# SiLU as one activation, constants and weights set up in another order, the causal mask inside the decay's matmul, and the scorer beside the cumulative sums

**Profile.** The page is one execution under the profiler, slowest core; times in us unless marked ns, Lnnn a source line. Parts: engine busy times, 40 slices in busy tenths (PEclk is TensorE's granted clock), DMA queues, the critical chain, the costliest instruction groups (busy, mean ns, idle before and its releaser), DMA issues.

```text
span 396.6 us, 8748 instructions
## 1 busy us (share of the span) xinstructions
PE 351.7 (89%) x2616; PEld 248.5 (63%) x2616; DVE 305.4 (77%) x839; ACT 243.0 (61%) x659; POOL 291.2 (73%) x786
## 2 busy tenths in 40 slices
PE   1367989898999999999999999999999999999995
PEld 1235665666676767676666766667676767566673
DVE  2784878697979788797969897688979696797643
ACT  2323666577767577667657676667667576655542
POOL 4975858675868879787878879686878878754463
PEclk9999999899999989999989999899999999899999
DMA  5200000000000100100010100001000000000001
GB/s 112 70 0 17 1 16 0 17 1 17 0 16 3 28 2 1 29 3 27 2 29 2 29 2 13 18 2 30 2 16 2 15 2 15 2 14 2 14 16 41
DMA packets 14759, 6.22 MB, mean 16 GB/s; under 512 B 4180, under 2 KB 14712, under 8 KB 14712
## 3 DMA queue, kind: packets, MB, share of 16 engines
q1 hardware_dynamic: 12648, 5.64, 5.1%
q10 hardware_dynamic: 2064, 0.02, 0.3%
HBM read 3.36 MB, written 2.10 MB: 14 GB/s over the span
## 4 chain that ended last, share of the span: by engine, by line
POOL 35%; PE 26%; DVE 18%; issue 13%; ACT 5%; DMA 1%; POOLq 0%; DVEq 0%; ACTq 0%
DVE acc L1078 6%; POOL sp L1403 3%; POOL sp L1402 3%; POOL base L1443 3%; POOL dtx L1380 2%; PE bank L607 2%; POOL fin L1459 2%; ACT h_hi L794 2%; PE bank L478 2%; DVE h_lo L1105 2%; POOL sqs L1426 2%; POOL lnw L1359 2%; POOL lt L1363 2%; POOL obuf L1463 2%; PE bank L537 2%
## 5 line engine op out<-in xcount | busy, mean ns | idle before, releaser
L1078 DVE SCALAR_TENSOR_TENSOR acc<-bank,cw,acc 128x253 f32<-128x253 f32 (+2 forms) x192 | 78.4, 471 | 0.9 <-ACT acc L765 0.9
L537 PE MATMUL bank<-h_hi,k 128*128 128x256 f16 x256 | 59.7, 274 | 0.0
L538 PE MATMUL bank<-h_lo,k 128*128 128x256 f16 x256 | 59.4, 273 | 0.0
L1105 DVE SCALAR_TENSOR_TENSOR h_lo<-bank,h_hi 128x512 f16<-128x512 f32 x64 | 44.0, 688 | 18.5 <-ACT h_hi L794 17.7
L1113 DVE TENSOR_TENSOR mix<-decay,bank 128x512 f32<-128x512 f32 x48 | 31.3, 680 | 15.4 <-ACT decay L800 15.4
L794 ACT ACTIVATE h_hi<-bank 128x512 f16<-128x512 f32 x64 | 37.8, 593 | 6.7 <-PE bank L538 4.9
L800 ACT ACTIVATE decay<-bank 128x512 f32<-128x512 f32 x48 | 29.0, 605 | 17.9 <-PE bank L453 17.9
L537 PEld LDWEIGHTS bank<-h_hi,k 128*128 128x128 f16 x256 | 25.8, 101 | 12.4 <-issue 10.2
L765 ACT ACTIVATE acc<-bank,cb_sb,cw 128x256 f32<-128x256 f32 x64 | 31.1, 575 | 1.8 <-PE bank L401 1.8
L1403 POOL TENSOR_TENSOR sp<-sp 128x8 f32<-128x8 f32 x112 | 24.4, 218 | 8.8
L1402 POOL TENSOR_TENSOR sp<-sp,nums 128x8 f32<-128x8 f32 x112 | 23.8, 213 | 8.8
(11 more groups left out here) (230 smaller groups left out, 1131.5 us busy)
## 6 DMA issues: line engine op xcount, KB each, us to landing
xall<-in_L_attn_x SPq DMA_DIRECT2D x16, 128.0 KB, 2.3
out<-obuf SPq DMA_DIRECT2D x16, 128.0 KB, 1.9
seg_r<-parts SPq DMA_DIRECT2D x48, 2.0 KB
inw_ld<-in_L_attn_in_w SPq DMA_DIRECT2D x1, 384.0 KB
k_ld<-in_L_ffn_k SPq DMA_DIRECT2D x1, 256.0 KB, 3.1
seg_l<-parts SPq DMA_DIRECT2D x16, 6.0 KB
outw_ld<-in_L_attn_out_w SPq DMA_DIRECT2D x1, 128.0 KB, 4.2
gatew_ld<-in_L_attn_gate_w SPq DMA_DIRECT2D x1, 128.0 KB, 3.9
```

What stands on the lines that cost most here:

```text
L537: mm(o, k1_16[:, k, m * P:(m + 1) * P], h1_hi[:, k, :], start=k == 0, stop=False)
L538: last = mm(o, k1_16[:, k, m * P:(m + 1) * P], h1_lo[:, k, :], start=False, stop=k == FB - 1)
L1078: v.scalar_tensor_tensor(acc[:, c, late:], src[:, i * T:(i + 1) * T - late], cw[:, c, k:k + 1], acc[:, c, late:], ALU.mult, ALU.add).then_ ...
L1105: v.scalar_tensor_tensor(lo[:, c, :], F[half][:, :].rearrange("p (c t) -> p c t", c=2), 0.0, hi[:, c, :], ALU.max, ALU.subtract).then_inc( ...
```

**Timings so far.**

- time, median of 3: 397.55 us (397.08 to 404.68)
- profiled execution, its own time: 398.32 us
- its span: 396.6 us
- PE busy: 351.7 us (89%)
- DVE busy: 305.4 us (77%)
- POOL busy: 291.2 us (73%)
- ACT busy: 243.0 us (61%)
- mean granted TensorE clock: 0.977
- chain that ended last: POOL 35%, PE 26%, DVE 18%, issue 13%, ACT 5%

**Reference program.**

```python
xn = layernorm(x)                                  # x: 16 x 256 x 128
# s: residual + memory layer; g: silu of a three-layer MLP with +-1 weights (256 -> 512 -> 512 -> 128)
zxbcdt = rmsnorm(xn) @ in_w.T                      # z 256, xBC 512, dt 4 heads
xBC = silu(causal_conv4(xBC) + conv_b);  dt = softplus(dt + dt_bias)
h_t = h_{t-1} * exp(dt_t * A) + dt_t * x_t (x) B_t ;  y_t = h_t . C_t + D * x_t
y = rmsnorm(y * silu(z), gnorm_w) @ out_w.T
scores = sigmoid(relu(y @ scorer_w1.T) @ scorer_w2.T)
# up to 50 best tokens are pooled; attention of y over the pool, a gate, and the residual
return x + s * g
```

**Change tried.** The edits go together:

- **SiLU.** ScalarE's own Silu replaces the pair of tanh and product for both halves of the convolution and for z; the VectorE operations go. The factors of 1/2 and 1/8 go too, and with them one GpSimd operation of a step. The gate of z gets two buffers.
- **Order in a step.** The transposes of the normalised input and the projection of dt come earlier on TensorE, the attention's transposes and copies move into the next step, and the attention's exp moves behind the last hidden layer on ScalarE, so that the three Silu calls have no Exp or Tanh between them.
- **Setup.** Constants are filled on VectorE at the start and shaped on GpSimd before the first normalisation; ScalarE takes the weights out of PSUM; the conversions of the sign weights are split and spread over the first step; the second normalisation no longer waits for the first one's stores. The statistics and factors of the normalisation have two buffers.
- **Mask.** The decay's matmul contracts 128 rows in the place of 15 on the diagonal blocks: the rows beyond the 15 carry a constant triangle, which masks all but the last 14 columns of each head. The extra mask matmul has 14 columns a head in the place of 128.
- **Scorer.** Its matmul is issued between the two matmuls of the cumulative sums, at another column position, and its result lies in other partitions.

```diff
+SEG = 3 + 3 * 4
+MASKED = 128 - SEG
...
-        mask = sb("mask", [P, HEADS, P], bf16)
+        mask = sb("mask", [P, P - 1 - MASKED], bf16)
...
-        seg_l = sb("seg_l", [3 + 3 * HEADS, T], bf16)
-        seg_r = sb("seg_r", [3 + 3 * HEADS, HEADS, T], bf16)
+        seg_l = sb("seg_l", [P, T], bf16)
+        seg_r = sb("seg_r", [P, HEADS, T], bf16)
...
+        pH = bank[7][HID:2 * HID, T:2 * T]
...
                 if has(n, -2):
-                    pe.wait_ge(S["h_ready"], n - 1)
-                mm(pC[:, :], a_sb[:, 0:HEADS], upto[:, :], start=True, stop=False)
-                mm(pC[:, P:T], a_sb[:, HEADS:2 * HEADS], upto[:, 0:P], start=False, stop=True).then_inc(S["cum_done"], 1)
+                    pe.wait_ge(S["yT_ready"], n - 1)
+                    pe.wait_ge(S["h_ready"], n - 2)
+                mm(pC[:, :], a_sb[:, 0:HEADS], upto[:, :], start=True, stop=False, tile_position=(0, 0))
+                if has(n, -2):
+                    scorer(n - 2)
+                mm(pC[:, P:T], a_sb[:, HEADS:2 * HEADS], upto[:, 0:P], start=False, stop=True,
+                   tile_position=(0, 0)).then_inc(S["cum_done"], 1)
...
-                last = mm(o, seg_l[:, s * P:(s + 1) * P], seg_r[:, :, t * P:(t + 1) * P], start=True, stop=s != t)
+                rows = P if s == t else SEG
+                last = mm(o, seg_l[0:rows, s * P:(s + 1) * P], seg_r[0:rows, :, t * P:(t + 1) * P], start=True, stop=s != t)
                 if s == t:
-                    last = mm(o, ident_bf[:, :], mask[:, :, :], start=False, stop=True)
+                    last = mm(o[:, :, MASKED:P - 1], ident_bf[:, :], mask[:, :].unsqueeze(1).broadcast_to([P, HEADS, P - 1 - MASKED]),
+                              start=False, stop=True)
                 last.then_inc(S["seg_done"], 1)
...
-                mm(bank[7][0:HID, T:2 * T], sw1T[:, :], yTall[:, b, :], start=True, stop=True).then_inc(S["h_done"], 1)
+                mm(pH, sw1T[:, :], yTall[:, b, :], start=True, stop=True, tile_position=(0, HID)).then_inc(S["h_done"], 1)
...
             conv_proj(0, 0, 1)
-            z_proj(0, 0)
             pe.wait_ge(S["weights_in"], 16 * N_W)
             transpose_weights(7, N_JOBS - 7)
-            pe.wait_ge(S["w_ev"], N_JOBS)
-            pe.wait_ge(S["consts"], N_CONSTS)
-            cum(0)
+            z_proj(0, 0)
             weight_products()
-            pe.wait_ge(S["w_ev"], N_JOBS + 5)
-            pe.wait_ge(S["w_mlp"], 4)
+
+            def first_step(b, par, half):
+                pe.wait_ge(S["consts"], N_EARLY)
+                pe.wait_ge(S["filled"], N_FILLED)
+                cum(b)
+                x_by_token(b)
+                norm_T(b + 1)
+                dt_proj(b + 1, 1 - par)
+                weight_products_2()
+                scores(b)
+                pe.wait_ge(S["w_out"], N_JOBS - 7 + 5)
+                pe.wait_ge(S["w_mlp"], 2)
+                layer1(b, par, 0)
+                layer1(b, par, 1)
+                conv_proj(b + 1, 1 - par, 0)
+                conv_proj(b + 1, 1 - par, 1)
+                pe.wait_ge(S["consts"], N_SEG)
+                segment(b, 0)
+                segment(b, 1)
+                pe.wait_ge(S["w_mlp"], 5)
+                layer2(b, 0, (0,))
+                segment(b, 2)
+                layer2(b, 0, (1,))
+                z_proj(b + 1, 1 - par)
+                layer2(b, 1, (0,))
+                recur(b, (0,))
+                cum(b + 1)
+                layer2(b, 1, (1,))
+                recur(b, (1,))
 
             def step(b, par, half):
                 x_by_token(b)
+                norm_T(b + 1)
                 if has(b, -1):
                     layer3(b - 1)
                     out_proj(b - 1)
-                norm_T(b + 1)
+                if has(b, -BLEND):
+                    attention_T(b - BLEND)
+                dt_proj(b + 1, 1 - par)
                 if has(b, -BLEND):
                     retrieve(b - BLEND)
                 if has(b, -1):
                     sum_squares(b - 1)
-                dt_proj(b + 1, 1 - par)
                 scores(b)
                 segment(b, 0)
                 layer1(b, par, 0)
@@ -648,8 +684,6 @@
                     key_T(b - PICK)
                 conv_proj(b + 1, 1 - par, 1)
                 segment(b, 1)
-                if has(b, -1):
-                    scorer(b - 1)
                 layer2(b, 0, (0,))
                 segment(b, 2)
                 layer2(b, 0, (1,))
@@ -664,8 +698,6 @@
                     pool_vectors(b - PICK)
                 recur(b, (0,))
                 layer2(b, 1, (1,))
-                if has(b, -ATTEND):
-                    attention_T(b - ATTEND)
                 recur(b, (1,))
                 if has(b, -1):
                     scorer_row(b - 1)
...
+            act.dma_start(nw_col[:, :], norm_w.rearrange("(p a) -> p a", a=1)).then_inc(S["in_w_in"], 16)
+            act.dma_start(dtw_ld[:, :], in_w[6 * P:NIN, :]).then_inc(S["in_w_in"], 16)
...
-            def conv_tanh(n, half):
+            def conv_silu(n, half):
                 act.wait_ge(S["conv_step"], 12 * n + 6 * half + 6)
-                act.wait_ge(S["xbc_ready"], 2 * n)
-                go(cth[:, 2 * half:2 * half + 2, :], acc[:, 2 * half:2 * half + 2, :], ACT.Tanh, scale=0.5).then_inc(S["cth_ready"], 1)
-
-            def z_tanh(n):
+                if half:
+                    act.wait_ge(S["g_done"], 2 * n)
+                    dst = bc[:, :, :]
+                else:
+                    if has(n, -2):
+                        act.wait_ge(S["xtok_done"], 4 * (n - 1))
+                        act.wait_ge(S["ysum_ready"], 2 * (n - 1))
+                    dst = xch[:, n % 2, :, :]
+                go(dst, acc[:, 2 * half:2 * half + 2, :], ACT.Silu).then_inc(S["xbc_ready"], 1)
+
+            def z_silu(n):
                 act.wait_ge(S["z_done"], TJ * (n + 1))
-                act.wait_ge(S["zg_ready"], n)
-                go(zth[:, :, :], pA[:, :].rearrange("p (c t) -> p c t", c=2), ACT.Tanh, scale=0.5 / WS).then_inc(S["zth_ready"], 1)
+                if has(n, -2):
+                    act.wait_ge(S["yg_ready"], n - 1)
+                go(zg[:, n % 2, :, :], pA[:, :].rearrange("p (c t) -> p c t", c=2), ACT.Silu, scale=1.0 / WS).then_inc(S["zg_ready"], 1)
...
             def step(b, par, half):
                 x_out(b)
+                xT_high(b + 1, 1 - par)
                 if has(b, -1):
                     squares(b - 1)
                     mlp_tanh(b - 1)
-                xT_high(b + 1, 1 - par)
+                if has(b, -BLEND):
+                    attention_out(b - BLEND)
                 if has(b, -PICK):
                     mean_score(b - PICK)
                 if has(b, -BLEND):
@@ -907,30 +997,29 @@
                 conv_start(b + 1, 0)
                 conv_start(b + 1, 1)
                 decay_exp(b, 1)
-                if has(b, -1):
-                    scorer_out(b - 1)
                 decay_exp(b, 2)
                 hidden_high(b, 1, 0)
                 if has(b, -PICK):
                     chosen_out(b - PICK)
-                conv_tanh(b + 1, 0)
-                z_tanh(b + 1)
+                conv_silu(b + 1, 0)
+                z_silu(b + 1)
                 cum_out(b + 1)
-                if has(b, -ATTEND):
-                    soft_exp(b - ATTEND)
+                if has(b, -1):
+                    scorer_out(b - 1)
                 if has(b, -PICK):
                     vectors_out(b - PICK)
-                conv_tanh(b + 1, 1)
+                conv_silu(b + 1, 1)
                 if has(b, 2):
                     normed(b + 2)
                 hidden_high(b, 1, 1)
                 if has(b, -ATTEND):
-                    attention_out(b - ATTEND)
+                    soft_exp(b - ATTEND)
...
+            v.memset(seg_r[:, :, :], -1.0).then_inc(S["filled"], 1)
+            v.memset(upto[:, :], 1.0).then_inc(S["filled"], 1)
+            for c, value in enumerate(NUMS.values()):
+                v.memset(nums[:, c:c + 1], value).then_inc(S["filled"], 1)
+            v.memset(mask[:, :], 0.0).then_inc(S["filled"], 1)
+            v.memset(seg_l[:, :], NEG).then_inc(S["filled"], 1)
+            dve.wait_ge(S["filled"], 4 + len(NUMS))
+            v.memset(seg_l[0:3, :], 1.0).then_inc(S["filled"], 1)
+            v.memset(ones32[:, :], 1.0).then_inc(S["filled"], 1)
             stats(0, 0, 0)
             dve.wait_ge(S["stats"], TJ)
             mean_var(0)
+            v.memset(earlier[:, :, :], EARLIER).then_inc(S["filled_late"], 1)
+            v.memset(big_row[:, :], BIG).then_inc(S["filled_late"], 1)
+            v.memset(one_row[:, :], 1.0).then_inc(S["filled_late"], 1)
+            v.memset(minus_big[:, :], -BIG).then_inc(S["filled_late"], 1)
...
-            def conv_silu(n, half):
-
-                dve.wait_ge(S["cth_ready"], 2 * n + half + 1)
-                if half:
-                    dve.wait_ge(S["g_done"], 2 * n)
-                    dst = bc[:, :, :]
```

(175 more changed lines are left out.)

140 lines of the change are left out of this document (61 added, 79 removed).

**After the run.** The edit saved 4.4% of the run time.

The changed kernel takes 379.31 us (median of 4, 378.02 to 380.39) against 397.31 us: 0.956 of the time before, 95% interval 0.9519 to 0.9601. The ratios here and in the table of the experiments leave out executions more than 1.5% above the fastest of the same kernel. The span of its profiled execution is 376.9 us, before 396.6.

A forecast was written before the change was run, and what follows sets the result against it. It took TensorE (busy 20.71 of 22.00 us in a middle step) and GpSimd's linked operations (17.92) as the bound. Its sum was 397.5 - 7 (steps) - 6 (setup) = 384.5 us, range 371 to 396.

The forecast's parts named there:

- The reason that it gave for the shorter steps: Middle step: TensorE and GpSimd have little left to give; TensorE loses about 1 us, GpSimd about 0.2, against table loads.
- This term of the sum: Setup: early constants, weights taken out on ScalarE, sign weights spread out; first step 7 us earlier, 1 given back, so 6.
- The 0.5 us a step: Middle steps: net gain expected after the table loads, 0.5 us a step, 7 us over 14 steps.
- TensorE's "1 us a step": Middle step: TensorE loses most of two 0.43 us mask matmuls and hides the scorer beside the sums, 1 us together.
- The table loads: ScalarE, each step: Silu needs another table than Exp and Tanh; two loads, 2.6 us, one eating part of 0.92 us.
- The way to the other side: Loads fall between convolution, Silu and copy of x; ScalarE sets the step, 0.9 us more, 404 us; slower by over 2%: 0.08.
- The 2.3 us taken from VectorE: Per step, two products of 0.81 us and a gate of 0.69 go; off the chain, except transposes no longer awaiting the gate.

**Why the prediction was right, and where it was off.**

It forecast 384.5 us (371 to 396) and faster; 379.3 us was measured, 18.0 less than before. Direction and range were right, and so was the larger cause, the setup. The reason that it gave for the shorter steps was wrong, and their number came out near by luck.

- **Main cause, first half: the setup.** The forecast took 7 us, 1 given back, from early constants, weights taken out on ScalarE and sign weights spread out. The copy of the first tokens started 10.5 us earlier, at 23.2 and not 33.75, and only 0.5 us was given back in the first step. This term of the sum was too small: 6 us forecast, 10.0 measured. Putting the filling and shaping of constants back on GpSimd behind the first normalisation, with nothing else undone, moved the start by 6.6 us and cost 6.5 in all. Putting the conversions of the sign weights back ahead of the first convolution moved the start by 2.7 us and cost 2.2. The remaining 1.2 us of the start, if the two add up, weren't isolated. The prediction read the constants as a delay of VectorE's second statistics, and so they were in the kernel before (there the chain of waits went from the last constant over two small operations to them, at 17.4 us). In the new kernel they would be a delay of the softplus, because the chain of the setup is two normalisations and a softplus on GpSimd from 4.7 to 20.5 us.
- **Main cause, second half: the order inside a step.** The forecast was 0.5 us a step, 7 us in all; the fourteen steps behind the first took 9.7 us less, all fifteen 9.2. With SiLU and order put back together the fifteen steps took 321.2 us, as before; with SiLU alone put back 314.3. So the order, which takes in the place of SiLU's VectorE operations, holds 6.9 us of it and SiLU 2.2; the order was not put back with SiLU kept. Mask and scorer, each put back alone, hold nothing (312.1 and 311.7 against 312.1), though with the old mask the median was 384.45 us, 5.1 more. The profiled one of those executions has its whole surplus in a last step with 17 us at half clock, and whether the mask has a part in that is open.
- **The 0.5 us a step.** An undisturbed step fell from 21.9 to 21.49 us, close to the forecast, but by other terms: with SiLU put back it took 21.63 us, with the order put back too 21.76, and the last 0.15 us to 21.91 is left for mask, scorer and what wasn't put back.
- **TensorE's "1 us a step".** The step that failed: mask and scorer were counted as 1 us a step because TensorE was busy for 20.7 of 22 us. The columns did go (a mask matmul fell from 425 to 193 ns), but in the new kernel a step took 21.46 us with either put back, and in the old order at most the 0.15 us just named is theirs. The chain of waits passes the decay's exponent only where ScalarE's order holds it. Busy time in the profile counts overlapping latencies, so it didn't show what the columns were worth.
- **The table loads.** That Silu needs another table was guessed rightly from the order of the calls: 33 loads of 1.28 us, 1 before. One of the two in a step does lie on the chain. It costs 0.13 us there, not 1.28: with Tanh in Silu's place, and so without the loads, a step took 21.36 us in place of 21.49, because then TensorE's own order (recurrence, transposes, last MLP layer, output projection, attention's transposes) holds the step. The Trainium skill (ScalarE: Activation LUTs, "What ACT_TABLE_LOAD costs") gives 1283 ns for a load and 2.66 us with a drain for a switch. The first number is that of every load here; of the drain the trace shows nothing: in a middle step the load starts 0.02 us after the activation before it, and the next one 0.01 us after the load.
- **The way to the other side**, ScalarE setting the step at 0.9 us more, didn't come: ScalarE does set it, but at 21.49 us, below the 21.9 us of an undisturbed step before.
- **The 2.3 us taken from VectorE** were put off the chain; right. SiLU as a whole was worth 0.14 us a step.
- **What the forecast left out: the clock.** Five of the fifteen steps before had a stretch of three to four us at 1.2 GHz on TensorE. They took 22.1 to 23.6 us, 1.4 to 2.1 more than the same steps after. One row of such a stretch (us, busy time of each engine, clock, DMA share, GB/s):

```profile
205.00:206.00 1.00, 1.00 (x4) 0.30 (x4) 0.62 (x4) 0.58 (x2) 0.51 (x3) 0.50 0.03 8
```

The five together took 9.3 us more, as much as the fifteen steps gained, but part of it was made up at once, since steps behind them were up to 0.6 us shorter than after. From the fifth step on, eleven steps took 243.2 us before and 236.6 after. At 21.91 us each they would have taken 241.0 before (an estimate), so about two thirds of the 6.6 us, 4.5, are the shorter loop, and the rest is the clock with what was made up. The first four steps, one stretch among them, gained 2.5 us. After the change no step but the first had a stretch. Of the seven profiled kernels with the new order none has one between 40 us and the last copy of the tokens; the two with the old order have five and three. The other executions are known by their mean clock alone, and it agrees: 0.952 to 0.973 in all four with SiLU and the old order put back, 0.972 to 0.995 in the four with SiLU alone. That the new order prevents the stretches is still only a correlation, and it isn't that TensorE pauses less: the changed kernel kept the full clock through a microsecond in which TensorE was busy for 0.02 us, and in the kernel before TensorE was busy for at least 0.41 us in each of the two microseconds ahead of every fall. The row of the changed kernel:

```profile
154.00:155.00 1.00, 0.02 (x1) 0.00 (x0) 1.00 (x4) 0.98 (x3) 0.84 (x3) 1.00 0.00 0
```

**What to carry to other kernels.**

Busy time near 95% didn't make TensorE's columns worth anything: before counting saved columns, look whether the chain of waits passes them. Work that the engine with the setup's longest chain need not do at that point (fills, shaping of constants) is best given to a waiting engine or put into the wait for the first input; here that was a third of the whole gain. When two paths through a loop are within 0.2 us of each other, work on one of them is nearly free and work saved on it nearly worthless: 2.6 us of table loads a step on ScalarE cost 0.13 us here, and the scorer's matmul taken off TensorE brought nothing.

**What the runs showed of the hardware that was not expected.**

- A table load took 1283 ns in each of the 33 cases, and could be hidden almost wholly (3.4 us of 42.3).
- TensorE's clock fell to 1.2 GHz inside steady work. In the kernel with SiLU and the old order put back it fell after a microsecond in which TensorE was busy for 0.15 us, and stayed low for some 7 us although it was shown as busy all the while. The Trainium skill (TensorE: Matmul & The Clock Gate, Part 1) says that the clock is throttled by default and released by activity. A fall after so short a busy time would agree, but the changed kernel had microseconds with 0.02 and 0.05 us of it at full clock, so the rows here don't bear out what made the clock fall. In the last step of the profiled executions with Tanh in Silu's place and with the old mask the clock fell, and stayed low for about 17 us, with TensorE shown as busy for the whole of each microsecond, and that made the end 7.5 and 7.7 us longer:

```profile
347.00:348.00 1.00, 1.00 (x6) 0.84 (x5) 0.42 (x1) 0.77 (x2) 0.00 (x0) 0.50 0.00 0
...
361.00:362.00 1.00, 1.00 (x6) 0.73 (x5) 0.00 (x0) 0.50 (x2) 0.92 (x2) 0.50 0.00 0
```

These are windows of the kernel with Tanh in Silu's place.
